# Output weights prepared behind the last Toeplitz product, and the first layer norm of the last stage in pieces

## What was changed

The four transpose groups leave the Toeplitz loop and stand behind its last product, two at once and two behind the first bias product. DVE scales the weights between and behind the first statistics. The first four tiles' statistics and deviations are made two tiles at a time instead of four, and the first eight transposes of `hatY` are issued tile by tile instead of behind both tiles. `yst` and `yr_r` count one more because of that. SP's load of unit 5 waits until `WoN` has been read.

```diff
                 if u == 0:
                     sp.wait_ge(S["prep_r"], 2)
+                if u == 5:
+                    sp.wait_ge(S["wo_tr"], QB)
...
             gp.wait_ge(S["prep_r"], 2)
-            rstd_y(0)
+            for u in range(EARLY // TPU):
+                ts = slice(TPU * u, TPU * (u + 1))
+                gp.wait_ge(S["yst"], u + 1)
+                rstd_of(mvy[:, ts, 1], mvy[:, ts, 0], sy[:, 0, 0, ts], sy[:, 0, 1, ts], TPU, S["yr_r"])
             residual(0)
...
-                act.wait_ge(S["yr_r"], v + 1)
+                act.wait_ge(S["yr_r"], u + 1 if u < 2 else v + 2)
...
-                    if half == HALVES - 1 and g in (26, 27, 30, 31):
-                        q = (26, 27, 30, 31).index(g)
-                        dve.wait_ge(S["wo_tr"], q + 1)
-                        if q >= 2:
-                            dve.wait_ge(S["t_mm"], HG + 30)
-                        dve.tensor_tensor(WoT[:, q, :], PS[:, 6 + q % 2, :], GA, ALU.mult).then_inc(S["wo_ev"], 1)
                     y_out(half * HG + g, g)
...
+            def wo_scaled(q):
+
+                dve.wait_ge(S["wo_tr"], q + 1)
+                dve.wait_ge(S["t_mm"], NG)
+                dve.tensor_tensor(WoT[:, q, :], PS[:, 6 + q % 2, :], GA, ALU.mult).then_inc(S["wo_ev"], 1)
+
+            def first_y_stats(u):
+
+                for c in range(TPU * u, TPU * (u + 1)):
+                    dve.bn_stats(ebs[:, c, 1, :], column(c)[:, HD // 2:, :]).then_inc(S["dchain"], 1)
+                nch[0] += TPU
+                dve.wait_ge(S["dchain"], nch[0])
+                for c in range(TPU * u, TPU * (u + 1)):
+                    ins = dve.bn_aggr(mvy[:, c, :], ebs[:, c, :, :].rearrange("p a s -> p (a s)"))
+                ins.then_inc(S["yst"], 1)
...
-            y_stats(0, range(TPS))
+            first_y_stats(0)
+            wo_scaled(0)
+            first_y_stats(1)
+            for q in range(1, QB):
+                wo_scaled(q)
             y_stats(1, range(TPS))
...
-                    if half == HALVES - 1 and g in (25, 26, 28, 29):
-                        q = (25, 26, 28, 29).index(g)
-                        pe.wait_ge(S["ld_wo"], 16 * QB)
-                        if q == 1:
-                            pe.wait_ge(S["prep_r"], 1)
-                        if q >= 2:
-                            pe.wait_ge(S["wo_ev"], q - 1)
-                        for o in range(QB):
-                            mm = pe.transpose(PS[:, 6 + q % 2, o * P:(o + 1) * P], WoN[:, o, q * P:(q + 1) * P], ident[:, :])
-                        mm.then_inc(S["wo_tr"], 1)
...
-            pe.wait_ge(S["wo_ev"], QB)
+            def wo_columns(q):
...
+            wo_columns(0)
+            wo_columns(1)
             pe.wait_ge(S["y_ev"], NG)
             pe.wait_ge(S["prep_r"], 2)
+
+            def first_t_y():
+
+                for t in range(TPU):
+                    pe.wait_ge(S["yh_r"], t + 1)
+                    for q in range(QB):
+                        i = (q % 2) * UW + t * P
+                        mm = pe.transpose(PS[:, q // 2, i:i + P], hatY[:, t, q * P:(q + 1) * P], ident[:, :])
+                        if t == TPU - 1 and q % 2:
+                            mm.then_inc(S["ty_mm"], 1)
...
-            t_y(0, 0)
-            t_y(0, 1)
             biases(-1)
+            wo_columns(2)
+            wo_columns(3)
+            first_t_y()
+            pe.wait_ge(S["wo_ev"], QB)
```

More of the change, by code:

```diff
@@ L507, in rstd_y @@
             def rstd_y(v):
-                gp.wait_ge(S["yst"], v + 1)
+                gp.wait_ge(S["yst"], v + 2)
                 if v >= 2:
@@ L995, in _ @@
                         last_weights(g)
+            def wo_scaled(q):
[10 more added lines that the diff above has]
+                ins.then_inc(S["yst"], 1)
             def y_stats(v, ts):
-                if v >= 1 and ts[0] == 0:
-                    dve.wait_ge(S["yst"], v)
+                if ts[0] == 0:
+                    dve.wait_ge(S["yst"], v + 1)
                 for t in ts:
-                    c = v * TPS + t
-                    dst, src = (ebs[:, c, 1, :], column(c)[:, HD // 2:, :]) if c < EARLY else (bs6[:, t, :], column(c))
-                    dve.bn_stats(dst, src).then_inc(S["dchain"], 1)
+                    dve.bn_stats(bs6[:, t, :], column(v * TPS + t)).then_inc(S["dchain"], 1)
                 nch[0] += len(ts)
@@ L1008, in y_stats @@
                     dve.wait_ge(S["dchain"], nch[0])
-                    if v >= 1:
-                        dve.wait_ge(S["yr_r"], v)
+                    dve.wait_ge(S["yr_r"], v + 1)
                     for t in range(TPS):
-                        c = v * TPS + t
-                        ins = dve.bn_aggr(mvy[:, t, :], ebs[:, c, :, :].rearrange("p a s -> p (a s)") if c < EARLY else bs6[:, t, :])
+                        ins = dve.bn_aggr(mvy[:, t, :], bs6[:, t, :])
                     ins.then_inc(S["yst"], 1)
@@ L1312, in _ @@
                     mm.then_inc(S["t_mm"], 1)
-            pe.wait_ge(S["wo_ev"], QB)
+            def wo_columns(q):
+                if q == 0:
+                    pe.wait_ge(S["ld_wo"], 16 * QB)
+                if q == 1:
+                    pe.wait_ge(S["prep_r"], 1)
+                if q >= 2:
+                    pe.wait_ge(S["wo_ev"], q - 1)
+                for o in range(QB):
+                    mm = pe.transpose(PS[:, 6 + q % 2, o * P:(o + 1) * P], WoN[:, o, q * P:(q + 1) * P], ident[:, :])
+                mm.then_inc(S["wo_tr"], 1)
+            wo_columns(0)
+            wo_columns(1)
             pe.wait_ge(S["y_ev"], NG)
             pe.wait_ge(S["prep_r"], 2)
+            def first_t_y():
[6 more added lines that the diff above has]
+                            mm.then_inc(S["ty_mm"], 1)
             def t_y(u, b):
```

## The computation

```python
mod = silu(c) @ wmod                      # six rows: sa, ca, ga, sb, cb, gb; |ga|, |gb| at least 0.25
h = layernorm(x) * (1 + ca) + sa
y = state_space_scan(h)                   # h_t = A h_(t-1) + B x_t, y_t = C h_t + D x_t, 16 states a channel;
x2 = x + ga * (h + gelu(layernorm(y) * ln_w + ln_b) @ W_out.T + b_out)
s  = (layernorm(x2) * (1 + cb) + sb) @ Win + bin
g  = sum over 16 of relu(s * W1 + b1) * W2, + b2
out = x2 + gb * (g @ Wout + bout)
```

## Baseline

| | |
|---|---|
| time, three runs | 753.96 us median (750.85 to 755.1) |
| profiled execution | 752.96 us, its span 751.0 us |
| PE busy | 703.9 us (94% of the span) |
| DVE, ACT, POOL busy | 524.6, 501.2, 467.1 us |

### One profiled run, no edit

How to read it: one execution, slowest core, us unless ns; L and a number is a source line. 1 busy time by engine, 2 the same in 40 slices (tenths; PEclk the granted TensorE clock), 3 DMA queues, 4 the chain that set the end, 5 groups by cost and what they waited for, 6 DMA issues and landing times.

```text
span 751.0 us, 24826 instructions
## 1 busy us (share of the span) xinstructions
PE 703.9 (94%) x10079; PEld 491.7 (65%) x10079; DVE 524.6 (70%) x1193; ACT 501.2 (67%) x1079; POOL 467.1 (62%) x684
## 2 busy tenths in 40 slices
PE   5797889999999899999699999999999999999997
PEld 4776777887899879888445545555545555545563
DVE  7887956744643568447445888878888878887676
ACT  1586978834223488444346998888898888898872
POOL 5665632543355505643589887888888888887610
PEclk9999999999999999999799999999999999999999
DMA  7978400277400002598503012232322232221113
GB/s 225 357 227 298 157 17 4 49 162 162 102 4 4 3 24 46 130 197 185 196 0 113 2 57 94 83 105 85 101 95 99 85 101 112 78 92 56 58 49 149
DMA packets 78210, 78.18 MB, mean 104 GB/s; under 512 B 16144, under 2 KB 49552, under 8 KB 78096
## 3 DMA queue, kind: packets, MB, share of 16 engines
q1 hardware_dynamic: 77072, 74.76, 33.4%
q10 hardware_dynamic: 1024, 1.84, 0.9%
HBM read 59.28 MB, written 17.30 MB: 102 GB/s over the span
## 4 chain that ended last, share of the span: by engine, by line
PE 50%; DVE 1%; POOL 0%; ACT 0%; DVEq 0%; issue 0%; ACTq 0%; POOLq 0%
PE PS L1336 31%; PE PS L1405 5%; PE PS L1383 4%; PE PS L1328 4%; PE PS L1370 4%; PE PS L1420 1%; PE PS L1346 1%; PE PS L1357 0%; ACT arenaC L686 0%; DVE ebs L1005 0%; PE PS L1350 0%; DVE arenaC L1021 0%; DVEq L87 0%; POOL sy L399 0%; DVE XY L859 0%
## 5 line engine op out<-in xcount | busy, mean ns | idle before, releaser
L1336 PE MATMUL PS<-arenaC,arenaA 128*128 128x512 f32 x512 | 242.3, 606 | 0.0
L1336 PEld LDWEIGHTS PS<-arenaC,arenaA 128*128 128x128 f32 x512 | 90.3, 191 | 87.9 <-issue 83.4
L1198 PE MATMUL PS<-arenaA,arenaC 64*64 64x80 f32 (+1 forms) x1792 | 119.0, 235 | 7.7 <-DVE arenaC L847 3.7
L1201 PE MATMUL PS<-arenaA,arenaC 64*64 64x64 f32 (+1 forms) x1792 | 117.1, 221 | 3.6 <-issue 3.4
L722 ACT ACTIVATE arenaA<-PS,ffc 128x256 f32<-128x256 f32 x224 | 112.2, 581 | 12.3 <-PE PS L1383 12.3
L1051 DVE SCALAR_TENSOR_TENSOR PS<-arenaA,ffc,PS 128x256 f32<-128x256 f32 x196 | 95.2, 486 | 21.7 <-ACT arenaA L722 5.7
L1198 PEld LDWEIGHTS PS<-arenaA,arenaC 64*64 64x64 f32 x1792 | 99.5, 140 | 14.3 <-issue 6.1
L1201 PEld LDWEIGHTS PS<-arenaA,arenaC 64*64 64x64 f32 x1792 | 102.5, 139 | 4.0 <-issue 4.0
L694 ACT ACTIVATE arenaA<-PS,lnwb 128x256 f32<-128x256 f32 x128 | 65.9, 576 | 44.6 <-PE PS L1328 44.6
L421 POOL TENSOR_TENSOR arenaC<-arenaA,par 128x512 f32<-128x512 f32 x64 | 66.0, 1041 | 38.2 <-DVE arenaC L847 13.4
L519 POOL TENSOR_TENSOR ROWS<-ROWS 128x512 f32<-128x512 f32 x64 | 81.6, 1275 | 5.3
(11 more groups left out here) (202 smaller groups left out, 1352.0 us busy)
## 6 DMA issues: line engine op xcount, KB each, us to landing
arenaC<-kernel_taps SPq DMA_DIRECT2D x64, 256.0 KB, 5.1
XY<-in_L_attn_x SPq DMA_DIRECT2D x38, 256.0 KB, 5.6
arenaC<-in_L_attn_x SPq DMA_DIRECT2D x15, 512.0 KB, 3.7
out<-arenaC SPq DMA_DIRECT2D x15, 512.0 KB, 2.7
arenaC<-in_L_attn_x SPq DMA_DIRECT2D x26, 256.0 KB, 4.9
XY<-in_L_wmod SPq DMA_DIRECT2D x6, 1024.0 KB, 9.1
XY<-in_L_attn_x SPq DMA_DIRECT2D x11, 512.0 KB, 3.7
out<-XY SPq DMA_DIRECT2D x10, 512.0 KB, 2.8
```

The source lines that it names most:

```text
L1198: pe.matmul(pv_ps(r)[e:e + BW, j, LW - nw:LW + NS], BDTs[e:e + BW, b, j, :], PV[e:e + BW, g, PW - nw:PW + NS], start=True, stop=True)
L1201: mm = pe.matmul(w_ps(r)[e:e + BW, j, LW - nw:LW], BDs[e:e + BW, b, j, :], WP[e:e + BW, g, L + 1 - nw:L + 1], start=True, stop=True)
L1336: mm = pe.matmul(PS[:, 2 + t, :], zT[:, u % 2, q, t * P:(t + 1) * P], WoT[:, q, :], start=False, stop=(q == QB - 1))
```

## A guess before measuring

PE, busy in 94% of the span, was taken to bound the kernel. Terms 2.9 + 1.25 + 0.75 + 0.3 = 5.2 us gave 747.8 from 752.96 or 748.8 from 753.96; forecast 748.2, range 745.2 to 751.7.

## On the chip

New time over old: 0.9934, so faster.

| | before | changed |
|---|---|---|
| time, 8 runs each, us | 754.18 median (750.85 to 755.1) | 748.86 median (745.67 to 750.56) |
| span of the profiled execution, us | 751.0 | 746.5 |

The ratio is 0.9934, 95% interval 0.9909 to 0.9958: 5.0 us less (3.2 to 6.9), or 5.3 by the medians. The forecast was 748.2, from a sum of 5.2 less. Timed again beside the kernel before, the change gave 747.69 against 754.19, ratio 0.9917 (0.9887 to 0.9948).

What follows compares the result with a forecast made beforehand.

Steps and rivals of the forecast that it cites:

- Weight transposes out of the loop: Toeplitz loop on PE: without four transpose groups of 0.58 us each, the last product ends 2.3 us earlier.
- the rival that the taps set the pace: Toeplitz loop: the taps' transfers keep its end from moving; gain only 2.9 us, 750.6; chance 0.13.
- DVE's tail: Loop's end on DVE: without the scaling, the last `y_out` follows PE directly; 0.6 us, 2.9 with the loop's term.
- Statistics and deviations of two tiles: DVE and POOL before ACT: two tiles take 2.81 us instead of 4.06 for four; 1.25 us saved.
- Transposes tile by tile: From ACT's start to `out1`: 3.4 us instead of 4.16, the first tile's transposes lying under ACT; 0.75 us saved.
- What was put ahead of `out1`: Sixteen weight transposes and four scalings between loop and `out1`: hidden, with 1.4 us of cover.
- The clock: PE's gap and `out1`: the clock falls, but loses 1.7 us instead of 2.04; 0.3 us gained.
- POOL, nothing at 5.2, a limit near 6.5: POOL's queue to unit 2: its extra small set costs nothing at a 5.2 us gain; hard limit near 6.5.
- My sign of being wrong: PE idle before `out1` of units 2 and 3 for gelu would show the prediction wrong; no size given.
- SP, nothing: SP's load of unit 5 waits for the fourth transpose group, 363.7 against 365.11 before; cost nothing.
- my second case: Rival: the clock holds through PE's gap and `out1`; 6.9 us, cut by POOL to about 6.5, 747.0; chance 0.11.
- my first: The forecast itself: the clock falls in PE's gap; gain 5.2 us, 748.2, own range 746.5 to 750; chance 0.66.

Runs made afterwards that it cites:

- e1: Only the move of the weight transposes and scalings behind the loop, against the kernel before; 752.22 us, ratio 0.9974.
- e4: The changed kernel with 5, 3 and 4 unread bf16 products in PE's waits ahead of `out1`; 748.84 us, ratio 0.9919 against the kernel before.
- e6: The changed kernel with two more unread products of 512 columns on POOL ahead of residual(1); 750.87 us, one run.
- e2: The changed kernel with weight transposes and scalings back in the loop, only the small pieces kept; 752.03 us, ratio 0.9978 against the kernel before.
- e7: The kernel before with 44 unread transposes of the identity in PE's gap ahead of the first `hatY` transposes; 751.11 us, one run.
- e9: The changed kernel, but SP issues unit 1's load only once unit 0's has landed; 749.41 us, one run.
- e5: The changed kernel, but ACT makes the first of POOL's three residual steps for unit 1; 753.53 us, one run.

## Review

### Why the prediction was right, by its steps

- **Weight transposes out of the loop, 2.3.** 14.60 less 12.13 is 2.5, 2.6 in the second profile, 2.8 in e1. Right; the rival that the taps set the pace is out, though PE did wait once for them in the last group in e4 (0.62) and in e6 (0.49), where 1.9 and 2.1 were left of the term.
- **DVE's tail, 2.9 with the first.** The statistics start 3.2 earlier from the mark. Right, 0.2 of it the term above.
- **Statistics and deviations of two tiles, 1.25.** From DVE's start to ACT's: 2.94 instead of 4.06, 1.1.
- **Transposes tile by tile, 0.75.** From ACT's start to `out1`: 3.27 instead of 4.09 by the timeline, 0.8, but with the clock held. Where it fell, which is the case that I reckoned with (0.24 us a transpose), it was 3.64 in the second profile and 3.61 in e2, so 0.45. The four terms make 5.1 with the clock held and 4.85 with it low, where I had 4.9. What was put ahead of `out1` was hidden, as reckoned: PE waits there for ACT (0.98, and 0.78 in the second profile), not for `wo_ev`.
- **The clock, 0.3.** This step failed as it was put. I had the clock fall as in the empty gap and lose 1.7 instead of 2.04. It is two cases: it held in three profiles of six, and the eight passes took 3.67 us, 1.9 less than before; it fell in three, and in the two where it was still low they took 5.40 and 5.66, 0.1 to either side of before. So the term is +1.9 or about 0, and 0.3 is neither. I had taken the 0.3 from PE's activity beginning again with the transposes at 363.1, while the rule beside it had them not count: the two don't go together. The rule that I drew on, that transposes do not count, is contradicted by e7's profile; the row that seemed to bear it out, transposes for 2.4 us at a clock already low, showed only that they had not raised it yet.
- **POOL, nothing at 5.2, a limit near 6.5.** Right in kind. With the clock held the gain is 7.0 at out1(1) (35.39 less 28.40) and 6.2 at out1(2): 0.8 is given back to POOL. The limit lies at 6.2. Part of it is the wait of 0.46 for unit 0's load, which I had not reckoned; in e9 without it 0.3 was given back. My sign of being wrong, PE idle ahead of `out1` of unit 2 for gelu, did appear in this profile (0.63): it shows the limit that goes with the held clock, not a POOL later than reckoned (34.19 after the mark, where my 380.3 is 33.9). In the second profile, with 4.7, POOL costs nothing.
- **SP, nothing.** Right: the loads of units 5 and 6 went out at 364.88, 16.9 after the mark instead of 18.7, and no run shows a cost.

So the profiled execution of the changed kernel was my second case (6.5 by POOL's limit, 6.1 measured from the mark), its second one was my first (5.2, 4.7 measured). The medians, 5.3 and 6.5 less, lie between the two and a little above them. The terms ahead of `out1` were right by their mechanism. That the total was right as well is in part luck: both cases lie within 1.4 us, and 748.2 is 5.8 below the 753.96 of the kernel before, since it is about the middle of two bases. The chances were not right: I gave 0.66 to 0.11 where the profiles show three to three.

Open is what decides in one execution whether the clock falls in this gap. The instructions and, until the clock falls, their times from the loop's end agree within 0.1 us in the two profiles of the changed kernel.

### What to carry to other kernels

Work that is woven into a stage which PE bounds cost its full time there (2.5 us here). Behind the stage, where PE had to wait for a chain over other engines anyway, the same work cost nothing, and in three of six profiles the clock held over it as well. Such a move makes the next engine in the chain visible (here POOL, by 0.8 us), so count its queue to the unit where it first bites (here unit 2), not only to the first. Compare executions from a mark just ahead of the change: medians of whole runs could not tell 1 us here, and the two profiles of before, in which the clock fell alike, agreed within 0.3 us from the mark.

### What the runs showed of the hardware that I had not expected

- With f32 transposes of 128 by 128 in PE's gap the granted clock stayed at 1.00: 44 in 5.0 us, then eight passes of `out1` in 3.70 us (e7, one profile). The Trainium skill ("TensorE: Matmul & The Clock Gate", Part 4) says that transpose mode does not count as PE activity the same way; here the measurement decides against that.
- With 24 transposes and one bias product in a gap of 7.1 to 7.7 us the same PE instructions kept the clock at 1.00 in three executions and lost it in three; with at most the bias product it lost it in three of three, and with sixteen transposes early in the gap (e1) in the one profile.
- An execution can be slower by 6 us ahead of the mark (e5: 354.02 against 347.98) without any instruction there being different, and have the shortest time behind it; 4.7 of the 6 are there at the first start-state products (156.48 against 151.78).
